# Moving the prologue's bonus add and gate product from GpSimd to VectorE, with a new order of maxima and feed-forward

**Trace summary.** The page is one execution under the profiler, slowest core; times in us unless marked ns, Lnnn a source line. Parts: engine busy times, 40 slices in busy tenths (PEclk is TensorE's granted clock), DMA queues, the critical chain, the costliest instruction groups (busy, mean ns, idle before and its releaser), DMA issues. The chain is left out here.

```text
span 767.3 us, 8640 instructions
## 1 busy us (share of the span) xinstructions
PE 665.2 (87%) x2970; PEld 295.3 (38%) x2970; DVE 587.6 (77%) x854; ACT 424.4 (55%) x579; POOL 88.7 (12%) x75
## 2 busy tenths in 40 slices
PE   2266988899999999899989999899998999899996
PEld 1133443244433356243433355233433355233254
DVE  3898888797877798987877688987978798566633
ACT  3456645556564564866564564956564564544733
POOL 3132211010000111210000021110000010000000
PEclk9988989699999999999999999999999999899998
DMA  8511341034030511243140410342140410223011
GB/s 242 184 28 56 82 100 39 14 84 109 22 91 28 125 41 29 70 97 91 26 104 28 124 41 15 84 97 61 36 97 15 111 41 19 62 58 83 2 42 55
DMA packets 64475, 52.39 MB, mean 68 GB/s; under 512 B 8240, under 2 KB 49456, under 8 KB 64432
## 3 DMA queue, kind: packets, MB, share of 16 engines
q1 hardware_dynamic: 62176, 51.57, 25.9%
q10 hardware_dynamic: 2256, 0.27, 0.3%
HBM read 22.33 MB, written 4.19 MB: 35 GB/s over the span
## 5 line engine op out<-in xcount | busy, mean ns | idle before, releaser
L1457 DVE TENSOR_REDUCE maxima<-scratch 128x1 f32<-128x512 f32 x256 | 171.6, 684 | 54.2 <-PE scratch L690 50.3
L1132 ACT ACTIVATE probs<-unit 128x1024 f32<-128x1024 f32 x128 | 129.7, 1019 | 125.1 <-PE unit L707 113.4
L690 PE MATMUL scratch<-stack 96*128 96x512 f32 x256 | 144.2, 577 | 16.6 <-DVE maxima L1457 13.8
L727 PE MATMUL mix_v<-probs,v_sb 128*32 128x512 f32 x512 | 138.9, 624 | 13.1 <-ACT probs L1132 12.1
L730 PE MATMUL mix_s<-probs,sum_w 128*32 128x512 f32 x512 | 138.8, 624 | 0.0
L566 POOL TENSOR_TENSOR num<-num,kt_sb 128x512 f32<-128x512 f32 x32 | 49.7, 1553 | 548.4 <-DVE num L1319 548.4
L707 PE MATMUL unit<-stack 97*128 97x512 f32 x256 | 94.5, 453 | 4.7 <-ACT v_sb L1071 2.6
L690 PEld LDWEIGHTS scratch<-stack 96*128 96x128 f32 x256 | 48.0, 189 | 123.7 <-issue 62.9
L707 PEld LDWEIGHTS unit<-stack 97*128 97x128 f32 x256 | 45.3, 194 | 62.3 <-issue 44.1
L639 PE MATMUL unit<-wv_sb,h_all 128*128 128x512 f32 x128 | 65.4, 609 | 0.0
L627 PE MATMUL unit<-h_all,wq_sb 128*128 128x512 f32 x104 | 55.4, 614 | 4.7 <-ACT x L1054 3.2
(11 more groups left out here) (189 smaller groups left out, 1004.3 us busy)
## 6 DMA issues: line engine op xcount, KB each, us to landing
stack<-parts SPq DMA_DIRECT2D x192, 128.0 KB, 2.4
f_in<-in_fside_BxSxS SPq DMA_DIRECT2D x32, 256.0 KB, 3.1
x_in<-in_x SPq DMA_DIRECT2D x16, 256.0 KB, 3.4
x_res<-in_x SPq DMA_DIRECT2D x16, 256.0 KB, 2.8
out<-x SPq DMA_DIRECT2D x16, 256.0 KB, 2.6
wq_sb<-in_L_attn_Wq SPq DMA_DIRECT2D x1, 1024.0 KB, 6.3
wk_sb<-in_L_attn_Wk SPq DMA_DIRECT2D x1, 1024.0 KB, 8.4
ratio<-in_L_ffn_weight SPq DMA_DIRECT2D x1, 1024.0 KB, 9.6
```

Of the source, the lines that this page charges most:

```text
L690: nc.tensor.matmul(dst[:], head[:, 0, P * t:P * t + P], head[:, 1, :], start=True, stop=True).then_inc(full, 1)
L727: nc.tensor.matmul(mix_v[64 * pr + D * j:64 * pr + D * j + D, :], v_sb[:, t, D * h:D * h + D], probs[:, slot(g, s), j, :], start=(t == 0), ...
L1132: nc.scalar.activation(probs[:, slot(g, s)], use.mem[:], ACT.Exp, scale=SCALE).then_inc(use.free, 1)
L1457: nc.vector.tensor_reduce(maxima[:, g % 2, i:i + 1], use.mem[:], AX.X, ALU.max).then_inc(use.free, 1)
```

**Old kernel.**

- time, median of three (lowest, highest): 769.14 us (767.21, 771.32)
- the profiled execution: its time, its span: 769.06 us, 767.3 us
- TensorE matmuls, busy: 665.2 us (87%)
- VectorE, busy: 587.6 us (77%)
- ScalarE, busy: 424.4 us (55%)
- GpSimd, busy: 88.7 us (12%), of it L566 49.7 us in 32 operations
- row maxima, L1457 on VectorE: 171.6 us in 256, idle before them 54.2 us

**Computes.**

```python
def bi_wkv(r, k, v, w, u, time_emb):          # k = v = fside; r = x
    decay = exp(-exp(w)) * (0.5 + 0.5 * tf)    # tf = sigmoid(sum(time_emb))
    ek, ekv = exp(min(k, 30)), exp(min(k, 30)) * v
    nf, df = scans forward of ekv, ek          # a = a * decay + x_t
    nb, db = scans backward of ekv, ek
    euk = exp(min(u + k, 30))
    num = nf + nb - ekv + euk * v              # euk * v: the bonus term
    den = df + db - ek + euk
    return sigmoid(r) * num / max(den, 1e-8) * (0.8 + 0.2 * tf)
def attn(h):                                   # 16 heads of 32
    q, k, v = h @ Wq, h @ Wk, h @ Wv
    std = softmax(q @ k.T / sqrt(32)) @ v @ Wo
    gsa = ...                                  # "splats": 8 affinities a head, of q and of k
    return (1 - blend) * std + blend * gsa
x = x + attn(bi_wkv(x, fside, fside, w1, u1, cond))
x = x + bi_wkv(x, fside, fside, w2, u2, cond) @ bw.T + bias   # bw = sign(W) * mean|W|
```

**Change tried.** For items 0 to 5 VectorE itself adds the bonus term, right behind the backward scan of the numerator, and multiplies by the gate, right ahead of the quotient. The feed-forward waits for each of its two PSUM units when it first writes it, no longer for both at its start; in the last batch it takes the first two output columns of input parts 0 and 1 before the other two columns. In the endings of batches 0 to 2 VectorE reads row maxima between the scan steps of slot 34, and no longer one at a fixed place behind the affinities. In batch 0 the affinities of keys are begun ahead of other work of the same step.

```diff
@@ -561,11 +561,13 @@
 
             def slot_passed(k):
                 for item in doing(k, "back_num"):
+                    if item.n < FIRST_ITEMS:
+                        continue
                     pool.wait_ge(bwd_done, 2 * item.n + 2)
                     pool.wait_ge(eu_v, item.n + 1)
                     nc.gpsimd.tensor_tensor(num[:, item.n % 2], num[:, item.n % 2], kt_sb[:, item.n % 2], ALU.add).then_inc(num_added, 1)
                 for item in ITEMS:
-                    if not item.second and max(item.at.back_num, item.at.inverse) == k:
+                    if item.n >= FIRST_ITEMS and not item.second and max(item.at.back_num, item.at.inverse) == k:
                         pool.wait_ge(inv_done, item.n + 1)
                         pool.wait_ge(num_added, item.n + 1)
                         nc.gpsimd.tensor_tensor(num[:, item.n % 2], num[:, item.n % 2], sig[:, item.n_x % 2], ALU.mult).then_inc(num_scaled, 1)
@@ -768,22 +770,21 @@
                         between(n)
                         n += 1
 
-            def feed_forward(b, parts_of=range(NT)):
+            def feed_forward(b, parts_of, columns=range(NT)):
                 uses = [unit_use("ffn", b, i) for i in range(NT // 2)]
                 us = [(use.mem, use.full) for use in uses]
-                if parts_of[0] == 0:
-                    for use in uses:
-                        least(pe, use.free, use.before)
                 for i in parts_of:
                     pe.wait_ge(h2_lo, b * NT + i + 1)
                     h_hi, h_lo = parts[:, 2 * (i % 2)], parts[:, 2 * (i % 2) + 1]
-                    for o in range(NT):
+                    for o in columns:
+                        if i == 0 and o % 2 == 0:
+                            least(pe, uses[o // 2].free, uses[o // 2].before)
                         w = sign_t[:, i, P * o:P * o + P]
                         nc.tensor.matmul(us[o // 2][0][:, o % 2, :], w, h_hi, start=(i == 0), stop=False)
                         mm = nc.tensor.matmul(us[o // 2][0][:, o % 2, :], w, h_lo, start=False, stop=(i == NT - 1))
                         if i == NT - 1 and o % 2:
                             mm.then_inc(us[o // 2][1], 1)
-                    if i < NT - 2:
+                    if i < NT - 2 and columns[-1] == NT - 1:
                         mm.then_inc(h2_used, 1)
 
             def turn_out(b, o):
@@ -863,7 +864,9 @@
                     turn_inputs(slot_of(b + 1, 0))
                 else:
                     project_out(b)
-                    feed_forward(b)
+                    for columns in (range(NT // 2), range(NT // 2, NT)):
+                        feed_forward(b, range(2), columns)
+                    feed_forward(b, range(2, NT))
                     for o in range(NT):
                         turn_out(b, o)
 
@@ -1138,12 +1141,14 @@
                         now = g * STEPS + s
                         if now or b == 0:
                             score_exps(b, g, s)
+                        if b == 0 and now == FORMS_AT[1] + 1:
+                            affinities_begun(0, 1)
                         slot_passed(slot_of(b, now))
                         window, _, ends = window_at(b, now)
                         if b == 0:
+                            if now == FORMS_AT[0] + 1:
+                                affinities_begun(0, 0)
                             for side in range(2):
-                                if now == FORMS_AT[side] + 1:
-                                    affinities_begun(0, side)
                                 if now == FORMS_AT[side] + 2:
                                     affinities(0, side)
                             if now == KEYS_AT + 1:
@@ -1317,6 +1322,10 @@
                     j = item.n % 2
                     dve.wait_ge(scaled, 2 * item.n + 2)
                     nc.vector.tensor_tensor_scan(num[:, j, back], line(item), num[:, j, back], 0.0, ALU.mult, ALU.add).then_inc(bwd_done, 1)
+                    if item.n < FIRST_ITEMS:
+                        dve.wait_ge(bwd_done, 2 * item.n + 2)
+                        dve.wait_ge(eu_v, item.n + 1)
+                        nc.vector.tensor_tensor(num[:, j], num[:, j], kt_sb[:, j], ALU.add).then_inc(num_added, 1)
                     between()
                 for item in doing(k, "fwd_den"):
                     j = item.n % 2
@@ -1384,6 +1393,9 @@
                         dve.wait_ge(qkv_out, (B - 1) * QKV_UNITS)
                 else:
                     least(dve, qkv_out, (b - 1) * QKV_UNITS)
+                    if n < FIRST_ITEMS:
+                        dve.wait_ge(num_added, n + 1)
+                        nc.vector.tensor_tensor(num[:, j], num[:, j], sig[:, item.n_x % 2], ALU.mult).then_inc(num_scaled, 1)
                     dve.wait_ge(num_scaled, b * NT + (ct + 1))
                     out_to, done, count = h1_of(b)[:, ct], h1_done, b * NT + (ct + 1)
                 nc.vector.scalar_tensor_tensor(out=out_to, in0=num[:, j], scalar=decays[:, b, item.second, NT:NT + 1], in1=den[:, j],
@@ -1538,7 +1550,7 @@
                             tile()
                         if b == 0:
                             now = g * STEPS + s
-                            for side in range(2):
+                            for side in (1, 0):
                                 if now == FORMS_AT[side] + 1:
                                     affinities_begun(0, side)
                                 if now == FORMS_AT[side] + 3:
@@ -1562,14 +1574,13 @@
                     slot_passed(ends[1])
                     affinities(b + 1, 0)
                     affinities_begun(b + 1, 1)
-                    slot_passed(ends[2])
-                    affinities(b + 1, 1)
                     tiles = list(range(SM_N))
 
                     def tile():
                         row_max(b, G + 1, tiles.pop(0))
 
-                    tile()
+                    slot_passed(ends[2], tile)
+                    affinities(b + 1, 1)
                     splat_sums(b + 1, tile)
                     slot_passed(ends[3], tile)
                     while len(tiles) > SM_N // 2:
```

**Estimate beforehand.** The kernel was taken as a chain passing from engine to engine, each part worth only what its own stage waits for. Terms 0.4 + 1.5 + 0.9 = 2.8 us, from 769.1 to 766.4 us, range 763.6 to 769.6.

**Effect.** Change in run time: -0.49%.

The kernel with the change took 766.69 us (median of 19 executions, 762.23 to 769.88), the kernel before alongside it 769.60 us (19, 764.77 to 773.87). The ratio is 0.9951 with a 95% interval of 0.9932 to 0.9970: a real gain of about half a per cent.

What follows compares the result with a forecast made beforehand.

Steps and rivals of the forecast that it cites:

- prologue: Whole prologue: 0.6 us an item left on VectorE, but eaten for the middle items; 0.4 us gained.
- endings of batches 0 to 2 together: Ends of batches 0 to 2: 0.9 us won less 0.4 charged, net 0.5 each, 1.5 us for three.
- last batch: Last batch: eight matmuls fill TensorE's 2.35 us hole; matmuls end near 759.6 instead of 760.5, 0.9 us gained.
- the later product eats the gain: Prologue, middle items: product 0.3 to 0.4 us later on VectorE delays ScalarE's next sigmoid exponential, eating the 0.6 us gain.
- awaiting the two PSUM units one by one: Ends of batches 0 to 2: four matmuls fill the 0.92 us wait before the feed-forward, 0.9 us gained each.
- the earlier maxima: Ends of batches 0 to 2: VectorE reaches the first maximum before its score tile, later tiles slip; 0.4 us charged each.
- The stall of 1.2 us: Batch ends: VectorE reaches the first maximum at about 615.5, its score tile starts at 616.27; some 1.2 us stalled.
- that part's time: Last batch: the third part's low half, ready at 755.85, sets the rest; 16 matmuls of 0.23 us follow.
- The way to the other side: Three batch ends: 1.2 us stall passes whole, hole merely moves; 3.7 us lost against 0.9 won, 772.0 us; slower 0.07.

Runs made afterwards that it cites:

- the prologue's part alone: Kernel before with only the add and product of items 0 to 5 moved to VectorE: 765.80 us against 770.01, ratio 0.9953.
- the feed-forward's part alone: Kernel before with only the PSUM units awaited one by one and the last batch's new column order: 766.10 us against 770.01, ratio 0.9936.

**Why the prediction was right in its sum and wrong in its parts.**

The forecast was 766.4 us (763.6 to 769.6); 766.69 was measured. Its sum of 2.8 us had three terms: prologue 0.4, endings of batches 0 to 2 together 1.5, last batch 0.9. The stages of the traces give 2.6, 1.6 and 0. That is 4.2 us, against 2.9 by the medians and 3.8 (2.3 to 5.2) by the ratio. Two errors cancelled in part, the prologue's 2.2 us too little and the last batch's 0.9 too much, and what is left lies within the scatter of the executions: that 766.69 came so close to 766.4 is luck. Two sums of the forecast are 0.1 us off as well: 769.1 less 2.8 is 766.3, and 3.7 lost against 0.9 won makes 771.9, not 772.0.

**The main cause of the gain** in the profiled stages is the prologue: the first row maximum starts 2.63 us earlier, 0.92 of it since the projection gets its last input earlier and 1.7 since TensorE's clock stayed full. It comes from one item of six, the last that the first batch's projection needs. With only that item's add and product moved to VectorE, the first maximum started at 84.93 us instead of 87.75; with only the three items ahead of it moved, at 87.60. The second cause is the feed-forward that awaits its PSUM units one by one, 2.5 us over three endings, of which the new order of maxima takes back 0.9. With the prologue's part alone the kernel took 765.80 us against 770.01, with the feed-forward's part alone 766.10.

**Prologue: mechanism right as far as it went, size wrong.** It was said that GpSimd's operations cost VectorE 2.0 us an item, that two operations of its own cost 1.4, and that for the middle items the later product eats the gain by way of ScalarE's exponential. All three are in the traces: the scans went from 2.23 to 1.20 us, the new operations take 0.69 and 0.67, and of 1.04 us won by the third item (its `h1` at 59.05 instead of 60.09) 0.07 us was left at the next step that waits for ScalarE. The term was mis-sized in two ways. The fourth item's own gain is 0.85 us, a scan of 2.23 us and 1.18 us of waiting for GpSimd's product less two operations (1.03 + 1.18 - 1.36). And the projection behind it was taken at the speed it had: in the kernel before it ran at half clock for some 3.4 us, with the change at the full clock, worth 1.7 us. Over eight traces, one execution of each kernel, it ran at the full clock in the four kernels that compute the fourth item on VectorE, at half in the three that don't, and at the full clock again when TensorE was only given transposes to do in the idle time ahead of it. Of the gate the Trainium skill, page "TensorE: Matmul & The Clock Gate", section "What's actually happening", says that activity releases the throttle; that last kernel agrees, with 1.00 where the kernel before had 0.50. Whether the kernel after keeps the full clock there in each of its executions is not shown.

**Endings of batches 0 to 2: sum right, split wrong.** It was said that awaiting the two PSUM units one by one gives 0.9 us an ending, and that the earlier maxima cost 0.4. The first holds: with the feed-forward's part alone the endings shortened by 0.81, 0.83 and 0.84 us. The second is not 0.4 in each ending but 0, 0 and 0.9: putting the old order of maxima back in the kernel after left batches 0 and 1 as they were and shortened batch 2's ending from 45.25 to 44.36 us. The stall of 1.2 us that was foreseen is there in batch 2, as 1.42 us. In batches 0 and 1 the inverse that runs before it covers 1024 columns, VectorE comes later, and the old order lost as much at the third score tile (0.64 and 0.67 us in the kernel before) as the new one does at the sixth (0.68). The forecast read one ending's rows and used them for three.

**Last batch: wrong.** It was said that filling TensorE's idle 2.35 us brings the end 0.9 us closer. At the full clock it brings nothing: from the last projection matmuls to the first output transpose the new order takes 12.76 us and the old one 12.77 in two kernels that kept it. Both wait for the third input part, which comes from ScalarE and VectorE: the wait was 0.66 us in the old order and is 2.44 in the new. The forecast had that part's time right (755.85 us in the kernel before) and the end that follows from it right to 0.3 us. The step that failed is what it was measured against: in the trace of the kernel before, seven of the matmuls ahead of that part started 0.43 us apart instead of 0.23, as the clock had fallen to 0.54, and the forecast took this for the old order's own pace. The clock fell there in three of five traces of the old order (13.41 or 13.42 us) and in none of three of the new. So the change may be worth up to 0.65 us in executions in which the old order loses the clock; that the new order is what keeps it up is not shown.

**The way to the other side** that was named, the maxima's stall passing whole into all three endings while TensorE's wait ahead of the feed-forward merely moves, came true in neither half: the stall cost 0.9 us in one ending of three, and the wait was gone in all three.

**One piece had no term:** in batch 0 the affinities of keys are begun earlier. No run has it alone; the four groups of batch 0 took 146.14 us with it and 146.49 without, and from 146.38 to 151.13 in kernels with the old code, so nothing is shown of it.

**What to carry to other kernels.**

Ask which item of a chain gates the next stage: of six items moved, the gating one alone brought the next stage forward by as much as all six, and what the ones ahead of it gained was waited off at the next hand-over. Before a stall is priced, read whether TensorE's clock was full there, and whether the same place looks alike in every repetition; one profiled execution holds falls of the clock that the next one may not have. Filling an engine's idle time moves the end only if the input that it needs last comes earlier, too.

**What the runs showed of the hardware.**

In the prologue, an operation of VectorE that came while GpSimd worked waited until GpSimd had ended, whether it was large or small: in the kernel before a `tensor_scalar` of 128 x 8 elements took 1.17 us beside GpSimd's add and 0.21 us in the kernel after, and a scan 2.23 instead of 1.20. That scan ended at 45.32 us, 1.09 after the add beside it (44.23). The Trainium skill, page "SBUF — State Buffer", section "SBUF: two separate sides", calls the port pair that the two engines share an exclusive lock and not a bandwidth split; the traces agree, the tiny operation and the scan both lost 1.0 us.

The length of the idle time by itself does not tell when TensorE's clock falls. Ahead of the same column it was 3.40, 2.13 and 2.27 us in the three kernels in which the clock then fell, and 2.25, 2.33, 1.54 and 1.83 us in four in which it stayed full; with transposes added in that time it was 0.18 us, and the clock stayed full as well. Whether the fourth item ran on GpSimd sorted the seven kernels without added transposes, three against four, with one execution of each; what else tells them apart stays open.
